# Wide centering products, 60 early groups, and two node steps without their feed-forward

**Profile.** How to read it: one execution, slowest core, us unless ns; L and a number is a source line. 1 busy time by engine, 2 the same in 40 slices (tenths; PEclk the granted TensorE clock), 3 DMA queues, 4 the chain that set the end, 5 groups by cost and what they waited for, 6 DMA issues and landing times.

```text
span 635.6 us, 14785 instructions
## 1 busy us (share of the span) xinstructions
PE 552.8 (87%) x4555; PEld 477.2 (75%) x4556; DVE 474.8 (75%) x1892; ACT 261.6 (41%) x697; POOL 409.5 (64%) x441
## 2 busy tenths in 40 slices
PE   3923999989999889999999999999999999999720
PEld 3921666657998779988888888888888888888610
DVE  6394888886566587787778788888888878876766
ACT  3394463324776334433333333333333333334202
POOL 4075776655776677777777777777777777770005
PEclk9999999996999979999999999999999999999955
DMA  9426669873555544444444445444444444440006
GB/s 234 101 65 182 187 181 262 208 235 101 157 158 151 169 129 127 131 134 127 131 127 131 127 133 146 128 132 134 133 125 133 126 133 127 132 127 24 2 0 201
DMA packets 58774, 87.28 MB, mean 137 GB/s; under 512 B 13310, under 2 KB 45581, under 8 KB 58702
## 3 DMA queue, kind: packets, MB, share of 16 engines
q0 software_dynamic: 18816, 51.41, 29.2%
q1 hardware_dynamic: 38864, 33.38, 17.9%
q10 hardware_dynamic: 1022, 1.59, 0.9%
HBM read 70.33 MB, written 16.00 MB: 136 GB/s over the span
## 4 chain that ended last, share of the span: by engine, by line
PE 80%; DVE 11%; ACT 2%; issue 2%; DMA 2%; DVEq 1%; SPq 0%; POOL 0%; ACTq 0%
PE bank L1508 15%; PE bank L1489 14%; PE bank L1520 14%; PE bank L1292 9%; PE bank L1358 6%; PE bank L1479 4%; PE bank L1442 3%; PE bank L1432 3%; PE bank L1296 2%; PE bank L1320 2%; PE bank L1270 2%; PE bank L1366 2%; DVE acc L785 2%; DVE node_w L1257 2%; DMA acc<-in_x 1%
## 5 line engine op out<-in xcount | busy, mean ns | idle before, releaser
L508 POOL DMA_INDIRECT rows<-table,src_t x392 | 376.7, 961 | 142.5 <-issue 96.2
L1292 PEld LDWEIGHTS bank<-onehot,rows 128*128 128x128 f16 x1568 | 86.7, 99 | 36.0 <-issue 27.3
L874 DVE TENSOR_TENSOR acc<-bank,acc 128x192 f32 x196 | 69.1, 352 | 56.8 <-PE bank L1296 55.3
L1292 PE MATMUL bank<-onehot,rows 128*128 128x96 f16 x1568 | 98.7, 207 | 10.6 <-issue 4.2
L1508 PE MATMUL bank<-work,node_w 128*128 128x125 f32 x800 | 96.1, 278 | 2.9 <-ACT work L701 1.0
L1489 PE MATMUL bank<-node_w,acc 128*125 128x256 f32 x400 | 97.4, 387 | 0.0
L1508 PEld LDWEIGHTS bank<-work,node_w 128*128 128x128 f32 x800 | 91.3, 192 | 6.3 <-ACT work L701 5.9
L1520 PE MATMUL bank<-node_w,work 128*125 128x256 f32 x400 | 90.5, 379 | 0.0
L861 DVE TENSOR_SCALAR onehot<-keyrow,key_t 128x96 f16<-128x96 f16 x392 | 82.2, 268 | 8.3 <-PE bank L1296 1.4
L1489 PEld LDWEIGHTS bank<-node_w,acc 128*125 128x125 f32 x400 | 74.2, 190 | 10.6
L1520 PEld LDWEIGHTS bank<-node_w,work 128*125 128x125 f32 x400 | 73.1, 188 | 10.0
(11 more groups left out here) (238 smaller groups left out, 798.5 us busy)
## 6 DMA issues: line engine op xcount, KB each, us to landing
rows<-table,src_t POOLq DMA_INDIRECT x392
xt_d<-acc SPq DMA_DIRECT2D x25, 125.0 KB
work<-xt_d SPq DMA_DIRECT2D x25, 125.0 KB
work<-xn_d SPq DMA_DIRECT2D x24, 128.0 KB
work<-base_d SPq DMA_DIRECT2D x24, 128.0 KB
xn_d<-acc SPq DMA_DIRECT2D x25, 112.0 KB
base_d<-work SPq DMA_DIRECT2D x25, 112.0 KB
out<-node_w SPq DMA_DIRECT2D x5, 560.0 KB
```

What stands on the lines that cost most here:

```text
L508: return pool.indirect_dma_start(into, None, table, bass.IndirectOffsetOnAxis(ap=idx, axis=0))
L874: dve.tensor_tensor(acc4[:, :, :, ds(col, NODES)], sums, acc4[:, :, :, ds(col, NODES)], ALU.add)
L1292: pe.matmul(bank[b][:, h * WIN:(h + 1) * WIN], rows_k[k][:, part * C + h * P:part * C + (h + 1) * P], hot_k[k], start=k == 0 and part == 0 ...
```

**Timings so far.**

| what | value |
|---|---|
| time, median of 3 (lowest to highest) | 637.75 us (637.04 to 637.8) |
| the profiled execution's own time; its span | 637.34 us; 635.6 us |
| PE, DVE, ACT, POOL busy, share of the span | 87%, 75%, 41%, 64% |
| chain that ended last, by engine | PE 80%, DVE 11%, ACT 2%, issue 2%, DMA 2% |
| first product of the attention loop | 57.4 us |
| first root product of the node loop | 215.75 us |
| root product of one step to that of the next, in the loop | 244.24 to 259.18 us |
| first output store | 622.7 us |

**Computes.**

```python
xn = _layernorm(x)
# graph part: for each relation r, mean over the edges of that type
out = xn @ root_weight + bias
for r in range(4):
    msg = where(edge_type == r, (xn @ rel_weight[r])[src], 0)
    out += segment_sum(msg, dst) / maximum(cnt_r, 1)
h = tanh(out) * a + xn * (1 - a)          # a: sigmoid of a gate
# mix part: k and v normalised per head of 32, kv = k'v / N, q @ kv, then two layers with gelu
x = x + h + mix
# feed-forward: w = xn2 @ wr + br; the top half of the rows, less one, by w
y = (gelu(xn2[sel] @ w1 + b1) @ w2 + b2) * w[sel]
x = x + xn2 + scatter(y)
```

**Patch.**

- The centered weights come from 12 products of 128 columns (64 records become 24) in place of 32 products of 32 columns; ScalarE copies them out after the third chunk of x, not the second, and picks out the key and value columns in the copy.
- The planes of `acc` that ScalarE cleared chunk by chunk are cleared by GpSimd (three) and VectorE (five, three of them after the second chunk's statistics). The group bases are found one chunk earlier, the biases one later.
- 60 groups, not 52, are summed before the node loop (30 in the attention loop, 26 before); the loop takes 17 groups in three steps.
- In steps 10 and 18 no feed-forward is done, so that later steps work on an older tile; turned rows are kept in four buffers. Three tiles of it, not one, come after the loop, between the counting rounds.

```diff
-NODE_GROUPS = 6
-EARLY = GROUPS - (TILES - 1) * NODE_GROUPS
-KV_GROUPS, WEFF_GROUPS = 26, 5
-CAP_NODE = 960
+EARLY = 60
+PER_TILE = (17, 3)
+KV_GROUPS, WEFF_GROUPS = 30, 5
+CAP_NODE = 1060
+LATER = (10, 18)
+TURNED = 4
-CLEARED = 5
+CLEARED = 3
...
+        def first_group(t):
+            return EARLY + max(t - 1, 0) * PER_TILE[0] // PER_TILE[1] if t else 0
+        def node_groups(t):
+            return range(first_group(t), first_group(t + 1)) if 0 < t < TILES else range(0)
+        def ffn_tile(t):
+            r = t - 2 - sum(k < t for k in LATER)
+            return r if r >= 0 and t not in LATER else None
...
# GpSimd
-            pool.memset(count_words[:, :, 0:LOW // 2].bitcast(i32), 0).then_inc(cnt_cleared, 1)
+            pool.memset(count_words[:, :, 0:LOW // 2].bitcast(i32), 0)
+            pool.memset(planes[:, 0:CLEARED, 0:LOW], 0.0).then_inc(acc_cleared, 1)
...
# ScalarE
-                if c == 1:
+                if c == 2:
                     act.wait_ge(wkv_centered, 1)
                     for a in range(2):
-                        last = act.activation(wkv[:, a, :], bank[a][:, :], ACT.Copy)
+                        to = wkv[:, a, :].rearrange("p (t h j) -> p h t j", t=2, h=HEADS)
+                        act.activation(to[:, 0:5], bank[1 + a][:, 0:480].rearrange("p (h t j) -> p h t j", h=5, t=3)[:, :, 1:3, :],
+                                       ACT.Copy)
+                        last = act.activation(to[:, 5:8], last_heads(bank[(0, 3)[a]]), ACT.Copy)
                     last.then_inc(wkv_ready, 1)
-                if 0 < c <= CLEARED:
-                    last = clear(planes[:, c - 1:c, 0:LOW])
...
# VectorE
-            dve.memset(planes[:, CLEARED:2 * RELS, 0:LOW], 0.0).then_inc(rest_zeroed, 1)
+            dve.memset(planes[:, CLEARED:CLEARED + 2, 0:LOW], 0.0)
...
                     take_stats(c + 1)
+                if c == 0:
+                    dve.memset(planes[:, CLEARED + 2:2 * RELS, 0:LOW], 0.0).then_inc(rest_zeroed, 1)
                 invert_deviation(c)
...
# TensorE
             for a in range(2):
-                for h in range(HEADS):
-                    for t in range(2):
-                        k, first = divmod((h * 3 + 1 + t) * HEADC, P)
-                        last = pe.matmul(bank[a][:, t * C + h * HEADC:t * C + (h + 1) * HEADC],
-                                         wqkvT[:, k, a * P:(a + 1) * P], centering[:, first:first + HEADC], start=True,
-                                         stop=True)
+                for k in range(6):
+                    to = bank[1 + a][:, k * P:(k + 1) * P] if k < 4 else bank[(0, 3)[a]][:, (k - 4) * P:(k - 3) * P]
+                    last = pe.matmul(to, wqkvT[:, k, a * P:(a + 1) * P], centering, start=True, stop=True)
             last.then_inc(wkv_centered, 1)
+            pe.wait_ge(wkv_ready, 1)
...
                 agg_at(3)
-                if r.exists():
-                    ffn_up(r, 0)
-                    ffn_up(r, 1)
+                if f is not None:
+                    ffn_up(f, 0)
+                    ffn_up(f, 1)
                 agg_at(4)
                 agg_at(5)
-                if r.exists():
-                    ffn_down(r)
+                if f is not None:
+                    ffn_down(f, 0, t)
+                    ffn_down(f, 1, t)
...
-            ffn_up(last_tile, 0)
+            ffn_up(first, 0)
+            ffn_up(first, 1)
             count_round(0)
-            ffn_up(last_tile, 1)
+            ffn_down(first, 0, TILES)
             count_round(1)
-            ffn_down(last_tile)
-            for k in range(2, 8):
-                count_round(k)
+            ffn_down(first, 1, TILES)
+            count_round(2)
+            ffn_up(first + 1, 0)
+            count_round(3)
+            ffn_up(first + 1, 1)
+            ffn_down(first + 1, 0, TILES)
+            count_round(4)
+            ffn_down(first + 1, 1, TILES)
+            count_round(5)
+            ffn_up(first + 2, 0)
+            count_round(6)
+            ffn_up(first + 2, 1)
+            count_round(7)
+            ffn_down(first + 2, 0, TILES)
+            ffn_down(first + 2, 1, TILES)
```

More of the change, by code:

```diff
@@ L212, in gps_block @@
         bias_rows = acc[:, rest_at + 1160:rest_at + 1550].rearrange("p (k n) -> p k n", k=6)
-        bias_raw, bias_left = acc[:, rest_at + 1550:rest_at + 1556], acc[:, rest_at + 1556:rest_at + 1562]
-        bias_hi = acc[:, rest_at + 1562:rest_at + 1565].bitcast(bf16)
-        bias_lo = acc[:, rest_at + 1565:rest_at + 1568].bitcast(bf16)
+        bias_raw, bias_left = work[:, 3880:3886], work[:, 3886:3892]
+        bias_hi, bias_lo = work[:, 3892:3895].bitcast(bf16), work[:, 3895:3898].bitcast(bf16)
         xstat = work[:, 3700:3850].rearrange("p (t k) -> p t k", t=TILES)
@@ L236, in gps_block @@
         cap_g = work[:, 1262:1264]
+        gthird = work[:, 1264:1266]
         left_t = work[:, 1300:1300 + 2 * GROUPS].rearrange("p (s g) -> p s g", s=2)
@@ L265, in gps_block @@
         xn2 = work[:, 3786:4042]
-        xt3 = work[:, 4042:4292].rearrange("p (h n) -> p h n", h=2)
+        xt3 = [ctmp[:, 250 * k:250 * k + 250].rearrange("p (h n) -> p h n", h=2) for k in range(TURNED)]
         junk = work[:, 4292:4548]
@@ L296, in gps_block @@
             "edges_padded edges_in weights_in small_in ffn_w_in")
-        pool_link, dve_link, act_link, pool_consts, keys_ready, acc_cleared, cnt_cleared = sems(
-            "pool_link dve_link act_link pool_consts keys_ready acc_cleared cnt_cleared")
+        pool_link, dve_link, act_link, pool_consts, keys_ready, acc_cleared = sems(
+            "pool_link dve_link act_link pool_consts keys_ready acc_cleared")
         bases_ready, flags_ready, keys_made, rest_zeroed = sems("bases_ready flags_ready keys_made rest_zeroed")
@@ L345, in mix_groups, with ffn_before @@
             return range(first, last)
+        def first_group(t):
[5 more added lines that the diff above has]
+            return r if r >= 0 and t not in LATER else None
+        def ffn_before(t):
+            return sum(ffn_tile(k) is not None for k in range(t))
         def slot_of(g, k):
@@ L465, in _ @@
             pool.sem_inc(pool_consts, 1)
-            pool.iota(thr_i, pattern=[[NODE_GROUPS, TILES - 1]], base=EARLY, channel_multiplier=0)
+            pool.iota(thr_i, pattern=[[PER_TILE[0], TILES - 1]], base=PER_TILE[1] * (EARLY - 1) + 1, channel_multiplier=0)
             link(pool.iota(gcol_i, pattern=[[BLOCKS[0], 2]], base=0, channel_multiplier=1))
@@ L470, in _ @@
             link(pool.tensor_copy(gcol, gcol_i))
+            link(pool.tensor_scalar(gthird, gcol, float(PER_TILE[1]), None, ALU.mult))
             for blk in range(2):
-                pool.tensor_scalar(cmp_g[:, blk, :], thr, gcol[:, blk:blk + 1], None, ALU.is_le)
+                pool.tensor_scalar(cmp_g[:, blk, :], thr, gthird[:, blk:blk + 1], None, ALU.is_le)
             link(pool.tensor_scalar(cap_g, gcol, EARLY - 0.5, float(NO_CAP), ALU.is_gt, ALU.mult))
             link(pool.tensor_scalar(cap_g, cap_g, float(CAP_NODE), None, ALU.add))
-            pool.memset(count_words[:, :, 0:LOW // 2].bitcast(i32), 0).then_inc(cnt_cleared, 1)
+            pool.memset(count_words[:, :, 0:LOW // 2].bitcast(i32), 0)
+            pool.memset(planes[:, 0:CLEARED, 0:LOW], 0.0).then_inc(acc_cleared, 1)
             pool.wait_ge(edges_in, 16 * 9)
@@ L566, in _, with last_heads @@
             act.wait_ge(eps_ready, 1)
+            def last_heads(b):
+                return b[:, 0:288].rearrange("p (h t j) -> p h t j", h=3, t=3)[:, :, 0:2, :]
             act.activation(small[:, 43:44], eps_col, ACT.Sqrt)
@@ L611, in _ @@
                     last.then_inc(wkvt_ready, 1)
-                if c == 1:
+                if c == 2:
                     act.wait_ge(wkv_centered, 1)
                     for a in range(2):
-                        last = act.activation(wkv[:, a, :], bank[a][:, :], ACT.Copy)
+                        to = wkv[:, a, :].rearrange("p (t h j) -> p h t j", t=2, h=HEADS)
+                        act.activation(to[:, 0:5], bank[1 + a][:, 0:480].rearrange("p (h t j) -> p h t j", h=5, t=3)[:, :, 1:3, :],
+                                       ACT.Copy)
+                        last = act.activation(to[:, 5:8], last_heads(bank[(0, 3)[a]]), ACT.Copy)
                     last.then_inc(wkv_ready, 1)
-                if 0 < c <= CLEARED:
-                    last = clear(planes[:, c - 1:c, 0:LOW])
-                    if c == CLEARED:
-                        last.then_inc(acc_cleared, 1)
                 if c == 4:
@@ L689, in _, with take_turned @@
                 mix_step(i)
-            def node_step(t):
[L692 to L696, removed]
-                    act.activation(u[:TOK, :], own, ACT.Copy).then_inc(own_kept, 1)
-                if r.exists():
[L699 to L705, removed]
+            def take_turned(r):
+                act.wait_ge(turned2, r + 1)
+                wait_past(act, hid_done, 2 * (r - TURNED + 1))
```

(155 more changed lines are left out.)

**Effect.** The kernel now needs 2.9% less time.

The changed kernel takes 620.11 us (median of 4 runs, 618.05 to 620.48) against 637.77 us for the kernel before (637.04 to 637.89): a ratio of 0.9708, 95% interval 0.9678 to 0.9738, or 17.7 us less. The profiled executions took 620.48 and 637.34 us, with spans of 618.7 and 635.6 us.

A forecast was written before the change was run, and what follows sets the result against it. It took TensorE to bound the node loop, a TensorE-ScalarE-VectorE chain the start and VectorE's counting rounds the tail. Start 8 and skipped steps 6 off, tail 2.5 added: 637.75 - 8 - 6 + 2.5 = 626 us, range 619 to 632.

The forecast's parts named there:

- TensorE bounds the node loop: Node loop: TensorE was said to have no idle time worth naming there, so its work sets the loop's time.
- a limit of 11.4 us a step: Node loop: POOL (GpSimd), busy 114.04 of 150 us, was taken to need about 11.4 us of a 15 us step.
- The start, 8 us: Before the loop: wide centering products 8.2 us shorter, first reciprocal about 2.6 us later, cleared planes leaving ScalarE; 8 us off.
- Eight groups early, "nothing": Eight groups moved ahead of the node loop: about half a microsecond of TensorE each, eight fewer in the loop; no gain.
- Two skipped steps, 6 us: Node loop steps without feed-forward: some 12 us each given VectorE's and POOL's work, 3 us saved in each of two.
- The tail, 2.5 us longer: After the loop: three feed-forward tiles between counting rounds delay VectorE 5 us, a 2 us wait goes; net 2.5 us longer.
- The way to end slower: Skipped steps stay as long, two added tail tiles run at the lower clock: 648 us; slower given 0.04.

**Why the prediction was right, and where its reasons were wrong.**

The forecast was 626 us, 11.8 us less, in a range of 619 to 632; measured were 620.11 us, 17.7 us less. The direction and the range held. The account behind it did not: it named the wrong bound for the node loop, and it gave each part a worth of its own. Added one after the other, the new start was worth 9.0 us (forecast 8), the eight early groups 3.2 (forecast nothing) and the moved feed-forward with its longer tail 5.6 (forecast 3.5); with the last two in the other order they were worth 7.1 and 1.7. That the range still held, by 1.1 us, is luck as much as judgement.

**Main cause.** From its first gather on, the kernel, before and after, lasts as long as its 392 gathers of table rows take on GpSimd's queue, one in 1.25 us, with the pauses in which no slot for rows is free, plus the 65 us that follow the last gather. The change lets the first gather start 10.3 us sooner (47.41 us against 57.72) and shortens the stream from first to last by 7.1 us (505.4 against 512.5), since the eight groups moved ahead of the node loop use time in which the queue had paused (17.5 us of pauses ahead of 220 us, 9.7 after the change). 10.3 + 7.1 less 0.5 us at the end makes the 16.9 us between the profiled spans. Runs of the parts bear it out: the new start alone took 628.91 us (ratio 0.9839), the moved feed-forward alone 637.34 (0.9992), start and groups without the moved feed-forward 625.71 (0.9799), and with one of every two loop gathers left out, the moved feed-forward gained 11.6 us (630.10 to 618.52) where it had gained 0.5.

**"TensorE bounds the node loop."** This is the step that failed. The forecast took the loop's time to be TensorE's, since TensorE was busy in it nearly without a break. TensorE and the gather queue were almost equally long: a step of six groups needs 12 gathers, 15.0 us, and with half the gathers left out, so that TensorE set the pace, the steps took 14.93 us. In the kernel before, nine of the 24 steps kept TensorE's pace as well, but its last eight took 15.1 to 15.6 us, and from the first root product to the last the loop took 362.4 us, with half the gathers 355.5. Taking work from TensorE alone could therefore not help: the moved feed-forward by itself measured 637.34 us against 637.89. The row was there to be read: GpSimd busy 114.04 of 150 us, with 119 instructions and 0.30 us between any two, is 150 us. The forecast read 114 as slack and saw a limit of 11.4 us a step.

The Trainium skill, "Perfetto Trace Analysis", section "What 'DMA-bound' means", says that a kernel can be bound by the issuing engine's sequence of DMA instructions when its track is solid with them, and that the profiled time is then the making of descriptors and not the moving of data. The trace agrees in this: the queue is full while the DMA engines are busy for 0.46 of the time, at 131 GB/s, and a row's data arrive after its instruction has ended (2.97 us for one in the chain of before). It differs in that the track is not solid but busy for 76%, with 0.30 us after each gather. The Trainium skill, "Perfetto Trace Analysis", section "DMA Optimizations", says that balancing such issues across several engines may help; no run here shows what that would do for gathers.

**The start, 8 us.** Right in kind, short by 2.3. The products took 5.49 us, forecast 5.6, and ScalarE's wait for them fell from 10.60 to 0.42 us. The clear on VectorE did put the first reciprocal back, from 10.05 to 13.11 us, more than the 2.6 us allowed for. The five clears that left ScalarE had taken about 1.0 us each between its chunks of x, and the forecast gave them no worth. Together the first gather, which waits for the stored table, began 10.3 us sooner; no run tells the shares apart.

**Eight groups early, "nothing".** The forecast priced a group by TensorE alone, about half a microsecond early as in the loop. With the moved feed-forward in place the eight groups were worth 7.1 us (627.22 to 620.11), because each carries two gathers. From the first attention product to the node loop the changed kernel took 169.7 us in place of 158.2: TensorE was busy for 6.0 us more (156.3 against 150.4) and stood still for the other 5.5. Of its idle time 6.7 us lie in front of the products that read gathered rows and have no releaser in the profile, where the kernel before shows none; that it waited for rows there is likely and not shown. All that the faster start had won was spent by 216.8 us. It came back in the node loop, which had 16 fewer gathers to wait for. In these groups lies the use of the queue's pauses; they pay in full only while TensorE keeps up, which is what moving the feed-forward is for: with the early groups the move was worth 5.6 us, without them 0.5 (1.7 with the new start).

**Two skipped steps, 6 us.** VectorE's 12 us of work for a step were to hold a step without feed-forward at 12 us. With all gathers and nothing else changed, the gathers held it, at 14.02 and 13.99 us, and the move gave 0.5 us. Where the queue left room, VectorE was the limit, as named, but it was set too high: in the whole change the two steps took 9.64 and 11.47 us, VectorE was busy for 8.80 us of the first, and TensorE waited there for VectorE's one-hot matrices, with which it sums the rows, for 2.19 us (1.92 in the second, and 1.67 for rows). Part of this was lost again in the step behind, 16.39 and 15.87 us. There TensorE waited for VectorE once more the first time, and ran from 473.4 to 476.8 us at a granted clock of 0.50, the lower level, the second.

**The tail, 2.5 us longer.** It is 0.5 us shorter (28.55 us from the first scoring operation to the weighed rows, 29.04 before). The rounds kept their 2.36 us with a half of the upward products in each gap. Only the last down products held VectorE up: it waited 2.80 us for the sums that follow them, 1.17 before. Against that stood a wait of 1.86 us of before that is gone, and later rounds that took 2.57 us at the lower granted clock and now take 2.36.

**The way to end slower.** It was to have the extra tiles run at the lower clock level. The tail kept TensorE at work and its granted clock at 1.00; the lower level, 1.2 of 2.4 GHz, belongs to the tail of before, where TensorE idled between rounds. That rival had the sign wrong. Its own terms, 20 us more in the tail and 8 less at the start, also make 650 us and not 648.

**What to carry to other kernels.**

Add the fixed time between instructions to an engine's busy time before calling the rest slack: a queue that issues one gather after another can be full at 76% busy. Where two engines have nearly the same length in a loop, a part of a change that relieves one of them can measure as nothing alone (0.5 us here) and as 5.6 us together with its partner, so try the parts in pairs before discarding one. A stage that becomes longer can be the right price, if it is the stage in which the limiting queue used to pause.

**What the runs showed of the hardware.**

A gather of 128 rows of 1 KB kept the queue for 0.95 us (the median; the longest 1.23) plus 0.30 us, with the DMA engines busy for 0.46 of the time in the node loop as with up to 0.94 in the attention loop.

The centering records started 213 ns apart with 32 columns and with 128 columns (13.86 us for 64, 5.49 us for 24, of which the first took 374 ns): at this place a product four times as wide cost the same. In the node loop a record of 125 columns came every 120 ns (3.84 us for 32). The difference between the two places is the clock. The clock records of the kernel before begin at 60.9 us and those of the changed kernel at 22.8 us, and ahead of that the 1.00 of a window is no reading. Two other runs have earlier records. With the feed-forward moved alone, where the 64 narrow records again took 13.86 us, the granted clock was 0.50 (1.2 of 2.4 GHz) in all of their stretch, in which TensorE worked without a break. With the new start and the moved feed-forward it rose to 1.00 at 20.4 us, in the middle of the 24 wide records: they started 213 ns apart ahead of that and 111 to 112 ns apart behind it. The windows of these two runs:

```profile
14.00:27.40 13.40, 13.29 (x63) 13.29 (x63) 5.15 (x26) 2.01 (x6) 1.73 (x3) 0.50 0.63 155
```

```profile
16.31:20.40 4.09, 4.09 (x19) 4.09 (x20) 3.92 (x19) 4.09 (x12) 0.43 (x1) 0.50 0.98 259
20.40:21.20 0.80, 0.80 (x7) 0.60 (x6) 0.80 (x3) 0.80 (x4) 0.71 (x2) 0.99 0.77 256
```

TensorE's clock fell after it had waited for rows: with the feed-forward moved alone, two waits of 1.95 and 3.33 us in step 10 were followed by a stretch at a granted clock of 0.50, in which four root products took 1.92 us. A step earlier, at 1.00, they took 1.03 us.
